# The order of ScalarE's copies, statistics and evictions at the layer seams of a four-stage graph network, and the place of the gate matmuls on TensorE

**Profiler page.** One profiled execution on the slowest core, in us unless ns is written; L12 is line 12 of the kernel. 1 busy time (PEld: TensorE's weight loads), 2 busy tenths in 40 slices (PEclk: granted clock), 3 DMA queues, 4 the chain that ended last, 5 costly groups with the idle time before them and its releaser, 6 DMA issues.

```text
span 1891.9 us, 22532 instructions
## 1 busy us (share of the span) xinstructions
PE 1791.0 (95%) x7358; PEld 856.8 (45%) x7358; DVE 850.2 (45%) x1955; ACT 583.1 (31%) x1170; POOL 8.0 (0%) x29
## 2 busy tenths in 40 slices
PE   5878888898899999999999999999999999999998
PEld 3545555533333444444444444454444444444443
DVE  7777887366786221001122222525243342585123
ACT  2545554544586221111210010232322323223000
POOL 1000000000000000000000000000000000000000
PEclk9999999999999999999999999999999999999999
DMA  7999988820301311000001111700000010012011
GB/s 180 230 240 252 251 226 213 320 76 1 127 18 35 124 75 45 0 1 0 23 0 56 34 45 56 328 1 1 28 1 28 0 39 1 1 67 67 27 51 45
DMA packets 47606, 156.77 MB, mean 83 GB/s; under 512 B 9766, under 2 KB 11710, under 8 KB 38918
## 3 DMA queue, kind: packets, MB, share of 16 engines
q1 hardware_dynamic: 45616, 145.91, 25.9%
q10 hardware_dynamic: 1878, 9.44, 1.3%
HBM read 119.67 MB, written 35.65 MB: 82 GB/s over the span
## 4 chain that ended last, share of the span: by engine, by line
PE 77%; DVE 9%; DMA 6%; issue 3%; DVEq 2%; ACT 1%; SPq 0%; POOL 0%; POOLq 0%
PE psum L1439 30%; PE psum L1425 28%; PE psum L1689 7%; DMA adj<-in_L_gnn_basis 4%; PE psum L1640 2%; DMA hs<-in_L_gnn_basis 2%; PE psum L1346 1%; PE psum L1325 1%; PE psum L1523 1%; PE psum L1385 1%; DVE adj L825 1%; PE psum L1345 1%; PE psum L1536 1%; DVEq L654 1%; DVE hs L666 1%
## 5 line engine op out<-in xcount | busy, mean ns | idle before, releaser
L1439 PE MATMUL psum<-hs,adj 128*128 128x512 f16 x2880 | 636.2, 379 | 0.0
L1425 PE MATMUL psum<-wb,xt 128*128 128x512 f32 x1056 | 460.5, 595 | 3.1 <-DVE hs L1009 2.3
L1439 PEld LDWEIGHTS psum<-hs,adj 128*128 128x128 f16 x2880 | 281.1, 98 | 333.9 <-issue 11.0
L1425 PEld LDWEIGHTS psum<-wb,xt 128*128 128x128 f32 x1056 | 199.0, 191 | 249.3 <-issue 249.3
L1207 ACT ACTIVATE ua<-ua 128x512 f32<-128x512 f32 x60 | 37.8, 629 | 332.3 <-DVE ua L1018 184.6
L950 DVE TENSOR_TENSOR vt<-psum,adj 128x512 f32<-128x512 f32 x24 | 16.6, 691 | 271.9 <-PE psum L1425 271.9
L1014 DVE SCALAR_TENSOR_TENSOR vt<-psum,scl,xt 128x512 f32<-128x512 f32 x60 | 44.7, 745 | 194.1 <-PE psum L1439 194.1
L1425 PE MATMUL psum<-adj,xt 128*128 128x512 f32 x288 | 130.1, 594 | 0.0
L1689 PE MATMUL psum<-hs,adj 128*128 128x512 f32 x288 | 123.8, 592 | 0.0
L1195 ACT ACTIVATE lnst<-lnst,bcol 128x1 f32<-128x1 f32 x24 | 7.1, 295 | 282.1 <-DVE lnst L930 282.1
L1156 ACT ACTIVATE adj<-hs,pbias 128x512 f32<-128x512 f32 x108 | 69.1, 710 | 74.6 <-DVE adj L825 74.5
(11 more groups left out here) (247 smaller groups left out, 1819.9 us busy)
## 6 DMA issues: line engine op xcount, KB each, us to landing
hs<-in_L_gnn_basis SPq DMA_DIRECT2D x38, 960.0 KB, 14.8
adj<-in_L_gnn_basis SPq DMA_DIRECT2D x26, 960.0 KB, 16.2
aw_scratch<-xt ACTq DMA_DIRECT2D x12, 768.0 KB, 9.6
adj<-aw_scratch SPq DMA_DIRECT2D x1, 9216.0 KB, 36.5
x_scratch<-adj SPq DMA_DIRECT2D x24, 256.0 KB, 2.3
hs<-x_scratch SPq DMA_DIRECT2D x24, 256.0 KB, 2.6
ts_scratch<-adj SPq DMA_DIRECT2D x2, 2304.0 KB, 17.9
as_scratch<-adj SPq DMA_DIRECT2D x1, 4608.0 KB, 17.9
```

What stands on the lines that cost most here:

```text
L1425: x = pe.matmul(psum[:, bank, :], xt[:, i, k, :], w[:, k, :], start=first and k == 0, stop=last and k == 3)
L1439: x = pe.matmul(psum[:, i % 2 + (4 * half if own else 0), :], adj[:, m, j, P * i:P * i + P], hs[:, t, half, j, :], start=n == 1 or (own an ...
```

**Old kernel.**

| what | value |
|---|---|
| median of 3 executions | 1894.08 us (1893.71 to 1896.79) |
| profiled execution, its own time | 1893.71 us |
| profiled execution, span of the core | 1891.9 us |
| PE busy | 1791.0 us, 95% |
| DVE busy | 850.2 us, 45% |
| ACT busy | 583.1 us, 31% |
| granted TensorE clock, mean | 0.992 |
| chain that ended last, by engine | PE 77%, DVE 9%, DMA 6%, issue 3%, DVEq 2%, ACT 1% |
| of it, L1439 (`aggregate`) and L1425 (`rows`) | 30% and 28% |

**Task.**

```python
def rgcn(x, row, col, edge_type, basis, att, gate_w, root, bias):   # second network: two such layers
    w = jnp.einsum('rb,bio->rio', att, basis)
    x_j = x[col]
    msgs = [sigmoid(x_j @ gate_w[r, :, 0])[:, None] * x_j @ w[r] for r in range(2)]
    msg = jnp.where((edge_type == 0)[:, None], msgs[0], msgs[1])
    return segment_sum(msg, row) + x @ root + bias

def gin(h, src, dst, W, b, e):                                       # third network: five such layers
    z = (1.0 + e) * h + segment_sum(h[src], dst)
    return relu(z @ W + b)

x = layernorm(x + attention_network(x, ...))
x = layernorm(x + rgcn(relu(rgcn(x, ...)), ...))
x = layernorm(x + log_softmax(gin(gin(gin(gin(gin(x)))))))
support = x @ weight                                                 # fourth network
x = layernorm(x + segment_sum(support[src] * edge_weight[:, None], dst) + bias)
```

**Modification.** There are three parts. (1) In the seam from layer 2 to layer 3 ScalarE first copies the last turned tile of layer 2 to `xt` and then evicts the high halves of tiles 0 and 1 of layer 3, where it evicted them first. (2) In layer 7 the copy of turned tile i-3 stands behind the exponential, the logarithm and `rstd(i-1)` of the step instead of ahead of them; behind the loop, `rstd(11)` stands ahead of the copies of tiles 9 and 10, and the evictions of the first two tiles of layer 8 stand together ahead of the last copy. (3) In layers 1 and 2 TensorE runs `all_gates` ahead of both products of tile 1 and waits for the last copy of `xt` there, where it stood between the two products; the wait for `o_read` is replaced by that for `t_cp`.

```diff
--- before.py
+++ after.py
@@ -1209,17 +1209,6 @@
                 act.activation(kits[kit_of[r]]["mt"][:, i % 2, :, :].rearrange("p k n -> p (k n)"), ua[:, i % 2, :], ACT.Square,
                                accum_out=norm2[:, i:i + 1]).then_inc(v_ready, 1)
 
-            def u_hi_tile(r, i):
-
-                if r < 8 and i == 0:
-                    act.wait_ge(scale_ready, 1 + r)
-                act.wait_ge(u_ps, tick(r, i))
-                if r < 8:
-                    act.activation(hs[:, 0, 0, i, :], psum[:, U_BANK[i % 3], :], ACT.Copy, scale=scl[:, 0:1]).then_inc(u_hi, 1)
-                else:
-                    act.activation(sup[:, i, :], psum[:, U_BANK[i % 3], :], ACT.Copy).then_inc(u_hi, 1)
-
-            SOON = 2
 
             for l in range(2):
                 r = 1 + l
@@ -1242,44 +1231,51 @@
                             relu(r, i)
                     elif i < NT:
                         std(1, i)
-                    else:
-                        for soon in range(SOON):
-                            u_hi_tile(3, soon)
                     if i:
                         transposed(r, i - 1)
 
+            def u_hi_tile(r, i):
+
+                if r < 8 and i == 0:
+                    act.wait_ge(scale_ready, 1 + r)
+                act.wait_ge(u_ps, tick(r, i))
+                if r < 8:
+                    act.activation(hs[:, 0, 0, i, :], psum[:, U_BANK[i % 3], :], ACT.Copy, scale=scl[:, 0:1]).then_inc(u_hi, 1)
+                else:
+                    act.activation(sup[:, i, :], psum[:, U_BANK[i % 3], :], ACT.Copy).then_inc(u_hi, 1)
+
+            SOON = 2
             for l in range(5):
                 r = 3 + l
-                for i in range(SOON, NT):
+                for i in range(SOON if l else 0, NT):
                     u_hi_tile(r, i)
                 if l == 4:
                     act.preload_act_table_set("natural_log_exp_and_others")
-                for i in range(NT):
-                    if l < 4:
-                        relu(r, i)
-                        if i:
-                            transposed(r, i - 1)
-                        continue
-
-                    if i >= 3:
+                for i in range(NT + 1):
+                    if i < NT:
+                        if l < 4:
+                            relu(r, i)
+                        else:
+
+                            act.wait_ge(lsm_neg, i + 1)
+                            step(act.activation(kits[2]["mt"][:, i % 2, :, :].rearrange("p k n -> p (k n)"), ua[:, i % 2, :], ACT.Exp,
+                                                bias=sml[:, i % 2, 0:1], accum_out=sml[:, i % 2, 1:2]))
+                            act.activation(sml[:, i % 2, 2:3], sml[:, i % 2, 1:2], ACT.Ln).then_inc(lsm_exp, 1)
+                            if i:
+                                rstd(i - 1)
+                    if l == 4 and i == NT:
+                        rstd(i - 1)
+                    if l == 4 and i >= 3:
                         transposed(r, i - 3)
-                    act.wait_ge(lsm_neg, i + 1)
-                    step(act.activation(kits[2]["mt"][:, i % 2, :, :].rearrange("p k n -> p (k n)"), ua[:, i % 2, :], ACT.Exp,
-                                        bias=sml[:, i % 2, 0:1], accum_out=sml[:, i % 2, 1:2]))
-                    act.activation(sml[:, i % 2, 2:3], sml[:, i % 2, 1:2], ACT.Ln).then_inc(lsm_exp, 1)
-                    if i == NT - 1:
-                        transposed(r, NT - 3)
-                    if i:
-                        rstd(i - 1)
-                if l < 4:
+                    if l < 4 and i:
+                        if i == NT:
+                            for soon in range(SOON):
+                                u_hi_tile(r + 1, soon)
+                        transposed(r, i - 1)
+                if l == 4:
+                    transposed(r, NT - 2)
                     for soon in range(SOON):
-                        u_hi_tile(r + 1, soon)
-                    transposed(r, NT - 1)
-                else:
-                    u_hi_tile(8, 0)
-                    transposed(r, NT - 2)
-                    rstd(NT - 1)
-                    u_hi_tile(8, 1)
+                        u_hi_tile(8, soon)
                     transposed(r, NT - 1)
 
             for i in range(SOON, NT):
@@ -1476,15 +1472,15 @@
                     pe.wait_ge(col_read, min(r + 1, 8))
                 if i == 1 and r <= 2:
 
+                    pe.wait_ge(t_cp, tick(r - 1, NT - 1))
                     pe.wait_ge(acc_read, tick(r - 1, NT - 1))
-                    pe.wait_ge(o_read, tick(r - 1, NT - 1))
                 if r in (1, 2):
+                    if i == 1:
+                        all_gates(r - 1)
                     if i >= 2:
                         pe.wait_ge(u_lo, tick(r, i - 2))
                     b = 2 + 2 * (i % 2)
                     rows(b, i, wb[:, 0, :, :])
-                    if i == 1:
-                        all_gates(r - 1)
                     rows(b + 1, i, wb[:, 1, :, :]).then_inc(u_ps, 1)
                 else:
                     if i == 0:
```

**After the run.** Change in run time: +0.68%.

The changed kernel takes 1906.13 us, the median of 5 executions (1904.02 to 1909.74), beside 1894.08 us (1893.38 to 1897.26) for the kernel before: a ratio of 1.0068 with a 95% interval of 1.0053 to 1.0085, or 10 to 16 us slower. The profiled execution took 1909.38 us with a span of 1907.6 us. Part of its distance to the profiled execution of before, 1.65 us, had arisen ahead of all that the change touches: the last turn of layer 0 starts at 657.73 us before and at 659.38 us after, and over all profiled executions of this study it lies between 651.9 and 660.3 us.

A forecast was written before the change was run, and what follows sets the result against it. TensorE was taken to bound all three places, so its idle time counts: 8.1 us (layer 7) + 1.0 (seam to layer 3) + 0.0 (gates) = 9.1 us, giving 1903.2 us, with a range of 1899.5 to 1906.0 us.

The forecast's parts named there:

- the first wait: Layer 7: TensorE wants the bank at 1679.11 and gets it at 1680.9, so it idles 1.8 us.
- a loop over two steps: Layer 7, then on: two steps take 12.5 us where they took 11.2, about 1.3 us for each of three pairs.
- The path from the end of an aggregation to the next turn: Layer 7: 6.9 us from an aggregation's end to the bank's release, part of 12.5 us for two steps.
- The wait at the seam to layer 3: First high half of layer 3 evicted only behind ScalarE's copy, ending at 1182.9; the 2.27 us wait grows by 1.0 us.
- The end of layer 7: Turn of tile 9 waits for tile 8's copy: 2.9 us idle against 0.5 before; layer 7 loses about 8.1 us.
- The gates: Layers 1 and 2: 0.9 us idle for the last copy, against 0.75 us and about 0.4 us saved; near 0.
- The rival that it priced at 1894.5 us: Layer 7: copy slips into the three-step delay's slack, gates save 0.4 us; chances 0.03 for faster, 0.05 for the same.
- Nothing is given back behind layer 7: Behind layer 7: TensorE bounds everything there, so none of the lost time returns.

**Why the prediction was right in direction and missed in size.**

The prediction said slower by 9.1 us, at 1903.2 us with a range of 1899.5 to 1906.0 us. The kernel takes 1906.13 us, 12.05 us over the kernel before and just above that range, and the timed interval is 10 to 16 us slower. In the two profiles the stretches that the change touches are 14.05 us longer.

**The main cause is that ScalarE's copy of a turned tile in layer 7 stands behind a wait for VectorE's variance.** The copy frees the PSUM bank that TensorE needs for the next turn. With ScalarE's order in layer 7 changed alone, the kernel took 1904.11 us beside 1894.02 us before, and layer 7 with its end was 10.67 us longer. With the copy moved ahead of the two statistics operations, but still behind the exponential and the logarithm, the eight steps from the turn of tile 0 to that of tile 8 took 44.93 us as before, in place of 51.48 us. The prediction had this mechanism: the bank is released one step late, the first wait is 1.8 us (measured 1.76), then a loop over two steps holds. It said 5.8 us; measured were 6.55 us, since the first step lost 1.9 us and each pair took 12.77 us where it had said 12.5. The path from the end of an aggregation to the next turn, put at 6.9 us, took 7.13 us.

**The step that failed: every matmul behind a longer wait was priced at the duration it had before.** TensorE's granted clock falls to half, the 1.2 GHz level, behind the two longest new waits. At the seam to layer 3 the wait of 3.36 us (2.27 us before, clock 1.00 behind it) was followed by nearly 4 us at a mean clock of 0.53 to 0.61, which cost 1.69 us. At the end of layer 7 a wait of 3.09 us was followed by 4 us at 0.50 to 0.65, with a turn of 1.04 us in place of 0.66 and a product of 4.92 in place of 3.60. With three matmuls that nobody reads put into each of the two waits, everything else being the same, the next real matmul started when it had before (within 0.1 us), the clock stayed at 1.00, and the two stretches were 1.69 and 1.75 us shorter. So 3.3 to 3.4 us of the 14 are the clock. By the Trainium skill, "TensorE: Matmul & The Clock Gate", Part 1 (The HAM clock gate), half rate is the engine's idle state and activity lifts it; the trace agrees, with 0.50 to 0.65 behind the waits and 1.00 once they were filled. The same page of the Trainium skill, under "HAM oscillation", tells of a kernel whose matmuls start cold after each wait for data; here it is the two waits that the change made longest, and the sum lacked both.

**The wait at the seam to layer 3 was sized rightly.** The prediction said that the first high half can only be evicted behind the copy of the last turned tile and that the wait grows by 1.0 us. It grew by 1.09 us, from 2.27 to 3.36. The gap of 7.21 us in which ScalarE stood idle ahead of that copy had held the evictions before.

**The end of layer 7 was right in its wait and short by the clock.** The prediction said that the turn of tile 9 waits 2.9 us for the copy of tile 8, in place of 0.5 us. The wait is 3.09 us, in place of 0.48. The stretch grew by 4.27 us where 2.4 were said; with the wait filled it grew by 2.52 us. That the end has a second weak place was in no term: with the copies in the loop back in time, the last statistics operations ahead of the copy of tile 9 still made TensorE wait 2.11 us ahead of the turn of tile 10, and the end was 4.4 us longer than before, clock included. With the order of before put back there too, it was down to 0.44 us over the kernel before.

**The gates were put near 0 and cost 0.4 us.** TensorE now waits 0.78 us for the last copy, in both layers. The prediction weighed such a wait, which it put at 0.9 us, against 0.75 us saved between the products of layer 1 and 0.4 us in layer 2. Its own terms don't come out near 0: two waits of 0.9 us less 1.15 us are 0.65 us, and with the measured 0.78 us they give the 0.4 us that the profile shows (-0.14 us in layer 1, +0.53 us in layer 2).

**Two smaller slips of the working** change nothing. Its 1.8 us and three times 1.3 us add up to 5.7, not 5.8 us. The rival that it priced at 1894.5 us, a release that slips into slack, comes to 1894.7 us by its terms (1.0 less 0.4 us over 1894.08), which is no faster than before. That rival did not happen, since the release was the wait that ended last.

**Nothing is given back behind layer 7**, as the prediction said: the stretch from there to the end is 160.72 us before and 160.77 us after.

The stretches without the clock add up to 10.6 to 10.7 us (14.05 less 1.69 and 1.65 to 1.75), about 1.6 us over the prediction's sum, nearly half of it in the steps of layer 7 and a quarter at the gates; the clock makes the rest of the difference.

**What to carry to other kernels.**

Where an engine runs its instructions in program order, as ScalarE does in these timelines, an operation that frees a buffer for the bottleneck belongs ahead of any wait on another engine's fresh result that could make it late. Here the wait for the variance did that, at 6.55 us in eight steps, while a wait of 2.07 us for the input of the exponential ahead of the same copy cost nothing in those steps. When a change makes TensorE's waits longer, weigh for each of the longest what a fall of the clock behind it costs, here 1.7 to 2.9 us each, beside added waits of 1.1 and 2.6 us. If such a wait can't be avoided, a few matmuls that nobody reads can keep the clock up; here they did, and delayed nothing, because they ended ahead of the release.

**What the runs showed of the hardware.**

- The length of a wait alone does not tell whether the clock falls behind it. Behind the waits of 3.36 us at the seam and 3.09 us at the end of layer 7 it fell in all six cases. Behind 2.20 and 2.27 us at the seam it stayed at 1.00. Behind 2.11 us, with a wait of 0.95 us and a product of 3.6 us ahead of it, it was 0.50. And in the part that the change doesn't touch, one wait of 2.50 us, which ends at about 450 us in every profile, was followed by 2 us at 0.50 in three of the seven profiles (the changed kernel, the one with layer 7's order alone, the one with filled waits) and at 1.00 in the other four. So a wait between 2 and 3 us may or may not bring a fall here, and why is open.
- The same wait of 3.36 us cost 1.69 to 1.70 us of clock in three profiled executions and 2.92 us in a fourth (stretches of 491.26, 491.27, 491.27 and 492.49 us in place of 489.57), so this cost scatters from execution to execution.
- The stretches that the change doesn't touch and that lie behind it agree within 0.1 us between profiles (160.71 to 160.77 us for the last 160 us), while the first third of the kernel scatters by 8 us. Here the stretches told terms of 0.5 us apart that no median of whole times could.
